# Who makes the third partial sums of the last head group in the first attention layer of a post-norm decoder

**Profile.** How to read it: one execution, slowest core, us unless ns; L and a number is a source line. 1 busy time by engine, 2 the same in 40 slices (tenths; PEclk the granted TensorE clock), 3 DMA queues, 4 the chain that set the end, 5 groups by cost and what they waited for, 6 DMA issues and landing times.

```text
span 240.4 us, 3593 instructions; the slowest of 8 cores (238.1 to 240.4 us)
## 1 busy us (share of the span) xinstructions
PE 229.9 (96%) x1174; PEld 144.1 (60%) x1174; DVE 188.5 (78%) x267; ACT 146.3 (61%) x271; POOL 143.9 (60%) x155
## 2 busy tenths in 40 slices
PE   7999999999999979999999999999999999999990
PEld 7678878755445435447788887644443454468850
DVE  2569999978989989976771378968989898767953
ACT  4645552177699777861963451388777676715862
POOL 2069996049298951959891066079389805908543
PEclk9999999999999999999999999999999999999996
DMA  6998799482691040589058389672000000000004
GB/s 139 321 309 289 179 208 207 95 190 53 200 282 50 0 177 0 175 192 312 26 119 190 76 186 209 162 171 76 0 7 2 0 3 3 0 1 4 0 0 175
DMA packets 12196, 28.76 MB, mean 120 GB/s; under 512 B 4370, under 2 KB 4626, under 8 KB 11282
## 3 DMA queue, kind: packets, MB, share of 16 engines
q1 hardware_dynamic: 12178, 28.54, 44.8%
HBM read 14.70 MB, written 1.05 MB: 66 GB/s over the span
## 4 chain that ended last, share of the span: by engine, by line
PE 67%; SPq 8%; DVE 7%; DMA 7%; ACT 4%; issue 3%; POOL 1%; POOLq 0%; DVEq 0%; ACTq 0%
PE g L1475 15%; PE o_acc L1389 12%; PE x L1363 10%; PE x L1441 7%; PE g L1306 7%; PE g L1343 6%; PE s_acc L1405 4%; SPq L373 4%; DMA acc<-rotary 4%; DMA q_stack<-neg_rows 3%; PE x L1590 1%; PE x L1607 1%; DVE o_lo L1051 1%; DVE o_acc L964 1%; DVE s_acc L964 1%
## 5 line engine op out<-in xcount | busy, mean ns | idle before, releaser
L989 DVE TENSOR_REDUCE neg_max<-x 128x2 f32<-128x1024 f32 x64 | 75.6, 1214 | 9.2 <-PE x L1363 9.2
L770 ACT ACTIVATE prob<-g 128x512 f32<-128x512 f32 x112 | 60.8, 595 | 22.1 <-PE g L1475 21.7
L1475 PE MATMUL g<-q_stack,k_stack 98*128 98x512 f32 x128 | 46.6, 436 | 1.8 <-DMA q_stack<-neg_rows 1.6
L1475 PEld LDWEIGHTS g<-q_stack,k_stack 98*128 98x128 f32 x128 | 21.7, 187 | 35.9 <-ACT prob L770 22.7
L1363 PE MATMUL x<-k_stack,q_stack 96*128 96x512 f32 x128 | 38.9, 404 | 0.0
L548 POOL TENSOR_TENSOR acc<-res,prob 128x512 f32<-128x512 f32 x16 | 21.4, 1370 | 22.8 <-PE s_acc L1405 12.4
L548 POOL TENSOR_TENSOR acc<-prob 128x512 f32<-128x512 f32 x16 | 21.0, 1344 | 23.3 <-PE s_acc L1405 13.3
L1389 PE MATMUL o_acc<-prob,values 128*32 128x512 f32 x224 | 29.8, 604 | 0.0
L1363 PEld LDWEIGHTS x<-k_stack,q_stack 96*128 96x128 f32 x128 | 23.0, 189 | 7.4 <-DVE neg_max L989 2.5
L1306 PE MATMUL g<-x_hi,w_hi 128*128 128x512 f32 x48 | 19.5, 406 | 0.3 <-ACT x_hi L801 0.2
L1306 PE MATMUL g<-x_lo,w_hi 128*128 128x512 f32 x48 | 18.9, 394 | 0.0
(11 more groups left out here) (189 smaller groups left out, 445.6 us busy)
## 6 DMA issues: line engine op xcount, KB each, us to landing
k_stack<-prob SPq DMA_DIRECT2D x42, 128.0 KB, 2.4
q_stack<-o_hi SPq DMA_DIRECT2D x16, 128.0 KB, 2.5
q_stack<-acc SPq DMA_DIRECT2D x14, 128.0 KB, 2.3
prob<-xT SPq DMA_DIRECT2D x4, 256.0 KB, 4.8
prob<-a_wq SPq DMA_DIRECT2D x4, 256.0 KB, 8.2
acc<-rotary SPq DMA_DIRECT2D x2, 512.0 KB, 9.3
res<-rotary SPq DMA_DIRECT2D x2, 512.0 KB, 11.3
raw<-a_wv SPq DMA_DIRECT2D x1, 1024.0 KB, 11.8
```

Of the source, the lines that this page charges most:

```text
L770: act.activation(p_tile(layer, n)[:, c], G[i % NG][:, :], ACT.Exp, scale=SCALE).then_inc(g_evac, 1)
L989: dve.reduce_max(neg_max[:, a % 2, col:col + 2], X[n % NX][:, :].rearrange("p (t k) -> p t k", t=2), AX.X, negate=True).then_inc(x_done, 1)
L1475: pe.matmul(g_bank(("score", layer, n, c))[:, :], k_stack[0:98, slot, P * kt:P * kt + P], q_stack[0:98, slot, :], start=True, stop=True).t ...
```

**Old kernel.**

| | before |
|---|---|
| three timed runs, us | 243.68, 242.15, 243.96 (median 243.68) |
| profiled execution: time / span of the slowest core, us | 242.16 / 240.4 |
| PE busy | 229.9 us, 96% |
| DVE busy | 188.5 us, 78% |
| ACT busy | 146.3 us, 61% |
| POOL busy | 143.9 us, 60% |
| chain that ended last | PE 67%, SPq 8%, DVE 7%, DMA 7%, ACT 4% |

**Task.**

```python
x = _layernorm(x + _L0_attn_ref(x, Wq, bq, Wk, bk, Wv, bv, W0, b0))
x = _layernorm(x + _L0_xattn_ref(x, ctx_1024, ctx_1024, mask, Wq, Wk, Wv, Wo))
x = _layernorm(x + _L0_ffn_ref(x, Win, bin_, W1, b1, W2, b2, Wout, bout))
# in both attentions, per head
scores = jnp.einsum('bhqd,bhkd->bhqk', qh, kh) / jnp.sqrt(jnp.float32(HD))
attn = jax.nn.softmax(scores, axis=-1)
out = jnp.einsum('bhqk,bhkd->bhqd', attn, vh)
```

**Modification.** In the first layer (SELF) VectorE adds tile 2 of the last group onto `acc`, one addition for each head, in step 14. TensorE makes two calls of `sums` there, of `acc` and of tile 3, and waits for the four additions. The four low parts of the context, two in each of steps 14 and 15 before, all stand in step 15. The second layer keeps its three calls.

```diff
--- before.py
+++ after.py
@@ -253,7 +253,7 @@
 
         max_turned, negmax_ready, max_rows_in = sem("max_turned"), sem("negmax_ready"), sem("max_rows_in")
         p_used, acc_added, acc_finished = sem("p_used"), sem("acc_added"), sem("acc_finished")
-        acc_full = sem("acc_full")
+        acc_full, self_third = sem("acc_full"), sem("self_third")
         o_full, o_copied, s_full, s_read = sem("o_full"), sem("o_copied"), sem("s_full"), sem("s_read")
         inv_ready, o_scaled, o_hi_done, o_split = sem("inv_ready"), sem("o_scaled"), sem("o_hi_done"), sem("o_split")
 
@@ -1035,6 +1035,13 @@
                 dve.wait_ge(acc_added, acc_count(NGRP * layer + g, 1, c))
                 dve.tensor_tensor(acc[:, c], acc[:, c], p_tile(layer, n)[:, c], ALU.add).then_inc(acc_finished, 1)
 
+            def add_self_third(c):
+
+                n, q = STEPS - 2, NGRP - 1
+                dve.wait_ge(g_evac, GI["score", SELF, n, c] + 1)
+                dve.wait_ge(acc_added, acc_count(q, 1, c))
+                dve.tensor_tensor(acc[:, c], acc[:, c], p_tile(SELF, n)[:, c], ALU.add).then_inc(self_third, 1)
+
             def add_fourth(layer, g, c):
 
                 n, q = KT * g + KT - 1, NGRP * layer + g
@@ -1123,6 +1130,9 @@
                     if kt == (3 if g < 2 else 2):
                         for c in range(NC - dve_heads(g), NC):
                             add_third(layer, g, c)
+                    if layer == SELF and n == STEPS - 2:
+                        for c in range(NC):
+                            add_self_third(c)
                     between(n)
                 low_out(layer, NGRP - 2)
                 if layer == CROSS:
@@ -1173,8 +1183,8 @@
             def between_self(n):
                 if n == 12:
                     split_low("k1")
-                if n >= 14:
-                    split_low("ctx", 2 * (n - 14), 2 * (n - 13))
+                if n == STEPS - 1:
+                    split_low("ctx")
 
             attention(SELF, between_self)
             for t in range(QT):
@@ -1417,6 +1427,8 @@
                 if g == NGRP - 1:
 
                     pe.wait_ge(acc_added, acc_count(q, 1, NC - 1))
+                    if layer == SELF:
+                        pe.wait_ge(self_third, NC)
                     return sums(acc, start, stop)
                 pe.wait_ge(acc_added, acc_count(q, 2, pool_heads(g) - 1))
                 if pool_heads(g) < NC:
@@ -1483,8 +1495,9 @@
                     if n == STEPS - 1:
 
                         pe.wait_ge(s_read, NGRP * layer + NGRP - 1)
-                        sums(p_tile(layer, n - 1), True, False)
-                        sum_rest(layer, NGRP - 1, start=False, stop=False)
+                        if layer == CROSS:
+                            sums(p_tile(layer, n - 1), True, False)
+                        sum_rest(layer, NGRP - 1, start=layer == SELF, stop=False)
                         pe.wait_ge(g_evac, GI["score", layer, n, NC - 1] + 1)
                         sums(p_tile(layer, n), False, True).then_inc(s_full, 1)
                         weighted(layer, n)
```

**After the run.** Slower: a run takes 2.2% more time than it did.

| | before | after |
|---|---|---|
| timed runs, us | 243.68, 242.15, 243.96, 242.47, 243.53 | 248.36, 248.45, 248.75 |
| ratio to before, 95% interval | | 1.0223, 1.0173 to 1.0273 |
| span of the slowest core, profiled execution | 240.4 | 246.0 |
| PE, DVE, ACT, POOL busy, us | 229.9, 188.5, 146.3, 143.9 | 232.0, 193.9, 147.0, 146.5 |

Two further executions of the changed kernel (261.03 and 261.19 us, the second of them the one that was profiled first) had some cores at a mean clock of 0.89 against 0.99 on the others; they are left out of the table.

A forecast was written before the change was run, and what follows sets the result against it. TensorE, nearly without a gap at the end of the first attention, was taken to bound the kernel, with VectorE lacking room ahead of it. Group 3 starting 3.7 us late gave 243.7 + 3.7 = 247.4 us, range 244.6 to 249.2.

The forecast's parts named there:

- TensorE has no slack from the last output products on, so what is lost there reaches the end: End of first attention: TensorE idles only 0.17 us before group 3 and hardly waits to past 136 us.
- One call of sums less saves 0.87 us of TensorE: Sums at 102.53 to 105.13 us: four matmul pairs of the three calls go, 0.87 us of TensorE.
- The four additions take 4.7 us, in the place of the x_lo that had waited for GpSimd before: VectorE from 98.92 us: third additions take over x_lo's slots, 4.07 + 0.62 us less overlaps, ending near 103.6 us.
- A VectorE operation between two SBUF tiles waits for GpSimd's current one: During GpSimd's additions, w_lo and residual work: three x_lo took 4.07 us, o_lo 1.79 us, not 0.62 to 0.75 each.
- Two of the four moved x_lo are stretched, so the o_lo of group 2 is 3.7 us late: Behind the additions: two x_lo cost about 1.75 us each; o_lo near 110.1 us instead of 106.42 us.
- Group 3 follows 4.16 us after the sums are read: Chain from reading the sums to the last o_lo keeps 4.16 us; group 3 begins near 114.4 us.
- The strongest way to the other side: Moved subtractions not stretched by GpSimd: o_lo only 0.4 us later, TensorE's saved 0.87 us shows, end near 243.3 us.

**Why the prediction was right in its mechanism and short in its size.**

The kernel became slower because VectorE, which stands ahead of TensorE at the end of the first attention, got four additions more and, above all, because the work behind them then ran into GpSimd's: the low parts of the context (x_lo), and the o_lo of group 2, for which TensorE then waited. With GpSimd's later work held back until VectorE was through, and nothing of the change undone, the kernel took 245.25 us instead of 248.35, which is 1.0078 of the kernel before instead of 1.0213. The same hold in the kernel before changed nothing (0.9980, interval 0.9946 to 1.0015).

- *TensorE has no slack from the last output products on, so what is lost there reaches the end.* Right: counted from VectorE's reading of the sums of group 2, group 3 started 5.4 us later, and the span grew by 5.6 us.
- *One call of sums less saves 0.87 us of TensorE.* Right as work, worth nothing: the third additions end later than TensorE gets there, and it waited 1.94 us. With the call put back and the wait taken away, the additions going to a tile that nobody reads, the kernel took 248.41 us, the same.
- *The four additions take 4.7 us, in the place of the x_lo that had waited for GpSimd before.* Right to the tenth: 4.67 us, where four take 2.48 us alone; two of them were long.
- *A VectorE operation between two SBUF tiles waits for GpSimd's current one.* Right, and sharper than it was put: each of these additions and subtractions lasted about 0.68 or about 1.77 us, nothing between. The Trainium skill, SBUF — State Buffer, section "SBUF: two separate sides", says that VectorE (in a mode that takes both ports, or with two SBUF inputs while GpSimd reads SBUF) and GpSimd share one pair of ports, that whichever starts first has it for its whole instruction, and that the other "fully blocks". The trace agrees: the long ones are 1.09 us longer, a little less than the 1.29 us that a GpSimd addition of this size lasts alone (four in 5.17 us), and a VectorE operation that came in the middle of a GpSimd addition, the product of o_raw and inv_sum at 98.10 us, lasted 1.25 us.
- *Two of the four moved x_lo are stretched, so the o_lo of group 2 is 3.7 us late.* This is the step that was too small. The forecast took GpSimd's next work, its w_lo, to start 8.63 us behind the reading of group 2's sums, as on the core profiled before (104.59 - 95.96), so that two x_lo fit ahead of it. On the core that ended last it started 7.59 us behind the reading (103.91 - 96.32); one x_lo fit, three were stretched, and the four took 5.74 us. Of the eight cores three started it 7.6 us behind the reading and had three long x_lo, two at 8.4 and 8.6 us and had two, and three at 8.8 to 8.9 us and had one. The kernel before has the same spread, 7.6 to 8.9 us, but its profile had been read on one core. The three cores with one long x_lo ended first (243.5 to 244.3 us), the others at 245.3 to 246.0 us, and the time is that of the last. Counted on the slowest core: six long operations between the two readings of sums instead of three (3 x 1.09 = 3.3 us), four additions more (4 x 0.62 = 2.5 us), less 1.0 us in which VectorE had idled before; that makes 4.8 us, and 4.5 us were measured.
- *Group 3 follows 4.16 us after the sums are read.* Missed: it followed after 5.08 us (111.37 to 116.45 us). What the clock costs was left out of the sum altogether: TensorE had waited 3.56 us, and from 112.9 to 115.9 us its products of 512 columns started 0.43 us apart, not 0.23. The granted clock was 0.77 of full speed over 110 to 115 us on this core, and 1.00 on core 1, which had waited at most 1.4 us at a time for its o_lo:

```profile
110.00:115.00 5.00, 3.68 (x11) 2.93 (x12) 4.00 (x6) 0.72 (x1) 3.67 (x3) 0.77 0.91 274
```

```profile
110.00:115.00 5.00, 4.50 (x20) 3.40 (x19) 3.04 (x6) 0.73 (x1) 4.86 (x4) 1.00 0.97 300
```

  The columns are the stretch and its length, the busy time of PE, PEld, DVE, ACT and POOL with the number of instructions, the granted clock, the share of the DMA engines and GB/s. On core 1 group 3 came 4.14 us behind the reading, so the lower clock cost the slowest core 0.94 us here. Five of the eight cores fell to the lower clock in the stretch, the five that ended last. The Trainium skill, TensorE: Matmul & The Clock Gate, section "Part 1: The HAM clock gate", gives 1.2 GHz for the cold clock and 2.4 GHz for the warm one, and 426.7 ns from start to start for 512 columns at the lower; the 0.43 us here agree.

- *The strongest way to the other side: GpSimd does not stretch the moved work, and the time ends near 243.3 us.* GpSimd did stretch it. But where it was made not to, the time was 245.25 us and not 243.3. The additions themselves, stretched by GpSimd's own additions, and TensorE's wait for them still cost 0.8%.

Taken together: 3.7 us were forecast and 5.2 us measured, with 4.5 us from VectorE and 0.9 us from the clock in the trace of the slowest core. The forecast was 247.4 us, in a range from 244.6 to 249.2 us; 248.75 us lies inside it, since the range was wide enough for a third long x_lo and for the clock, which the sum did not have.

Of the last 1.9 us, which stay when GpSimd is held, about 0.7 us are TensorE's wait for the additions. With the additions going into a spare tile, so that nobody waits for them, and GpSimd held, the kernel took 244.06 us (1.0037) instead of 245.25 us (1.0078), and the mean span of the eight cores lay 1.14 us above that of the kernel before instead of 1.81 us. The wait was followed by the lower clock on two of the eight cores of the profiled execution. How the other 1.1 us divide stays open: group 3 starts some 0.8 us later behind the reading than on the middle core of the kernel before (15.16 us against 14.37), and in the second layer TensorE waited 0.9 to 2.4 us for a transfer on five cores with GpSimd held, and 0.9 to 1.4 us on four with the spare tile too, where it waited 0.3 us at most in the kernel before; no run here separates the two.

**What to carry to other kernels.**

Before work is moved to an engine, ask what it does between two reads that the bottleneck waits for, and what its neighbour runs at that time; here 2.5 us of additions cost 5.2 us, since they pushed other work under GpSimd's and the longer waits let TensorE's clock fall. Where VectorE has work on a path and GpSimd has work that can wait, let GpSimd's start hang on VectorE's last urgent result: one wait gave back 3.3 us. And where two queues meet at another moment on each core, read the start of the neighbour's work on all cores before it goes into a sum, and reckon with the worst core, not with the one that was profiled.

**What the runs showed of the hardware that was not expected.**

- How long VectorE waited for GpSimd differed from core to core: four like subtractions took 3.58 us on one core and 5.74 us on another in the same execution, and 6.86 us (four long ones) in the kernel with the o_lo put first.
- GpSimd pays too: its four additions from 94.74 us took 7.45 us on core 4, where four took 5.17 us earlier in the kernel before. The first of them took 2.81 us, while VectorE ran four short subtractions on end (93.92 to 96.41 us); so the two do not simply take turns.
- VectorE's multiplication of a PSUM tile with an SBUF tile lasted 0.69 us while GpSimd ran (113.16 us, core 4), its 32x32 transposes 0.71 us: these were not held up.
- A single wait of 3.56 us was followed by some 3 us at the lower clock, and so was one of 1.93 us on a core of the kernel with GpSimd held (granted clock 0.78 from 100 to 105 us). On core 1 of the changed kernel, with waits of 1.4 us at most, the clock stayed up.
